# Packed q chunks, earlier loads of the TSSA and FFN weights, and the FFN's negated maxima on ScalarE

### What is the reference?

```python
h = concat(cls, patches(x) @ W + b, txt)                # 37 + 77 tokens
# attention, 16 heads of 16 channels, causal
q, k, v = split(layernorm(h) @ Wqkv + bqkv)
h += softmax(q k^T / 4 + causal) v @ Wproj + bproj
# mixture of 8 experts, the best two for each token
h += sum_e weight[t, e] * (gelu(ln(h) @ W1[e] + b1[e]) @ W2[e] + b2[e])
# TSSA, 16 heads
w = ln(h) @ qkv_w.T
s = sum(normed(w, over tokens) ** 2, over a head's channels) * temp
pi = softmax(s, over heads)
h += (-w * pi / (1 + dots(pi, w * w))) @ out_w.T + out_b
# sparse FFN
x = ln(h)
score_out, score_in = (softmax(gelu(batch_norm(conv(x))) @ lin_w.T + lin_b) for each of two branches)
top32_out, top32_in = (each score where it is among the row's 32 largest, else 0)
h += (x @ weight) * top32_out + (x * top32_in) @ weight + bias
```

### Which lines change?

- Projection: GpSimd packs the 16 real q columns of two heads into one chunk of 32 (WQP); VectorE packs the biases alike. There are 8 q chunks in place of 16. VectorE adds the bias and writes the pair to the even head's place, and a stream shuffle writes the same rows, with the two halves of each 32 partitions swapped, to the odd head's place. The order on TensorE is k/v, q pair, k/v.
- Attention: the first group reads QA and KVA without a copy; GpSimd copies the second group's at the start of the stage.
- The loads of the TSSA and FFN weights move from TSSA's block to the list stage, behind the load of the second expert; their tiles are allocated for the whole kernel. An unused semaphore of the token stage is dropped (not shown).
- FFN: ScalarE negates the row maxima, ahead of its exponentials.

The diff, cut to its core (the waits on the TSSA loads have a new name on all engines, shown once):

```diff
@@ allocations @@
+        AW = sb("tssa_w", [128, KT, C])
...
+        FB = sb("ffn_bias", [T, C])
...
+            WQP = psb("wq_pairs", [128, KT, NH // 2, 32])
+            BQO = psb("bq_odd", [128, NH])
+            BQP = psb("bq_pair", [128, NH // 2])
@@ attention projection, gpsimd @@
                         pool.wait_ge(v_frame_set, 1)
                         pool.memset(VS[:, :, :, HD:HD + 1], 1.0).then_inc(v_frame_set, 1)
                         pool.wait_ge(attn_w_loaded, 16 * n_loads)
+                        for o in range(2):
+                            pool.tensor_copy(WQP[:, :, :, o * HD:o * HD + HD], WQ[:].rearrange("p k (n o r) -> p k n o r", o=2, r=32)[:, :, :, o, 0:HD]).then_inc(odd_w_made, 1)
                         for g in range(G):
                             pool.wait_ge(xn_ready, g * GB + GB)
                             hs = H[:, g * GB:g * GB + GB, :]
@@ attention projection, scalar @@
                             act.activation(KVA[:].rearrange("p g (t c) -> p g t c", c=NH)[:, :, :, c], bank[c % 2][:, 0:GT].rearrange("p (g t) -> p g t", t=T),
                                            ACT.Identity, bias=BKV[:, c:c + 1]).then_inc(kv_made, 1)
                         act.wait_ge(kv_made, NH)
-                        act.activation(KV[:], KVA[:, 0, :], ACT.Copy).then_inc(kv_copied, 1)
-                        act.wait_ge(kv_copied, 1)
@@ attention projection, vector @@
                         dve.wait_ge(consts_loaded, 16)
                         dve.tensor_copy(IB[:], ID[:])
                         dve.tensor_copy(MK[:], MF[:]).then_inc(mask_made, 1)
-                        for c in range(NH):
-                            dve.wait_ge(q_in_psum, c + 1)
-                            dve.tensor_scalar(QA[:].rearrange("p g (t c) -> p g t c", c=NH)[:, :, :, c], bank[2 + c % 2][:, 0:GT].rearrange("p (g t) -> p g t", t=T),
-                                              BQ[:, c:c + 1], None, ALU.add).then_inc(q_made, 1)
+                        swap = [(r + HD) % 32 for r in range(32)]
+                        dve.stream_shuffle(BQO[:], BQ[:], swap).then_inc(odd_b_made, 1)
+                        dve.wait_ge(odd_b_made, 1)
+                        dve.tensor_tensor(BQP[:], BQ[:, 0::2], BQO[:, 1::2], ALU.add).then_inc(odd_b_made, 1)
+                        dve.wait_ge(odd_b_made, 2)
+                        for n in range(NH // 2):
+                            dve.wait_ge(q_in_psum, n + 1)
+                            qa = QA[:].rearrange("p g (t c) -> p g t c", c=NH)
+                            dve.tensor_scalar(qa[:, :, :, 2 * n], bank[2 + n % 2][:, 0:GT].rearrange("p (g t) -> p g t", t=T),
+                                              BQP[:, n:n + 1], None, ALU.add).then_inc(q_made, 1)
+                            dve.wait_ge(q_made, 2 * n + 1)
+                            dve.stream_shuffle(qa[:, :, :, 2 * n + 1], qa[:, :, :, 2 * n], swap).then_inc(q_made, 1)
                         dve.wait_ge(q_made, NH)
-                        dve.tensor_copy(Q[:], QA[:, 0, :]).then_inc(q_copied, 1)
-                        dve.wait_ge(q_copied, 1)
                         dve.wait_ge(mask_made, 1)
@@ attention projection, tensor @@
                                 mm.then_inc(xnT_in_psum, 1)
                         pe.wait_ge(attn_w_loaded, 16 * n_loads)
                         pe.wait_ge(xnT_ready, G * KT)
-                        for c in range(NH):
-                            for w, first, in_psum, emptied in ((WKV, 0, kv_in_psum, kv_made), (WQ, 2, q_in_psum, q_made)):
-                                if c >= 2:
-                                    pe.wait_ge(emptied, c - 1)
-                                for k in range(KT):
-                                    for j in range(GB):
-                                        mm = pe.matmul(bank[first + c % 2][32 * j:32 * j + 32, 0:GT], w[:, k, c * 32:c * 32 + 32],
-                                                       XTA[:, k, j].rearrange("p g t -> p (g t)"), start=k == 0, stop=k == KT - 1)
-                                mm.then_inc(in_psum, 1)
+
+                        def chunk(into, w, in_psum):
+                            for k in range(KT):
+                                for j in range(GB):
+                                    mm = pe.matmul(into[32 * j:32 * j + 32, 0:GT], w[:, k], XTA[:, k, j].rearrange("p g t -> p (g t)"),
+                                                   start=k == 0, stop=k == KT - 1)
+                            mm.then_inc(in_psum, 1)
+
+                        for n in range(NH // 2):
+                            if n:
+                                pe.wait_ge(kv_made, 2 * n - 1)
+                            chunk(bank[0], WKV[:, :, n * 64:n * 64 + 32], kv_in_psum)
+                            if n >= 2:
+                                pe.wait_ge(q_made, 2 * n - 3)
+                            else:
+                                pe.wait_ge(odd_w_made, 2)
+                            chunk(bank[2 + n % 2], WQP[:, :, n, :], q_in_psum)
+                            if n:
+                                pe.wait_ge(kv_made, 2 * n)
+                            chunk(bank[1], WKV[:, :, n * 64 + 32:n * 64 + 64], kv_in_psum)
@@ attention, gpsimd @@
                 @block.gpsimd
                 def _(pool):
-                    with pool.Fori(1, G) as g:
+                    pool.tensor_copy(Q[:], QA[:, 1, :]).then_inc(qkv_copied, 1)
+                    pool.tensor_copy(KV[:], KVA[:, 1, :]).then_inc(qkv_copied, 1)
+                    with pool.Fori(2, G) as g:
                         after(pool, s_in_psum, g * 16)
-                        pool.tensor_copy(Q[:], QA[:, bass.ds(g, 1), :].rearrange("p a n -> p (a n)")).then_inc(q_copied, 1)
-                        pool.tensor_copy(KV[:], KVA[:, bass.ds(g, 1), :].rearrange("p a n -> p (a n)")).then_inc(kv_copied, 1)
+                        pool.tensor_copy(Q[:], QA[:, bass.ds(g, 1), :].rearrange("p a n -> p (a n)")).then_inc(qkv_copied, 1)
+                        pool.tensor_copy(KV[:], KVA[:, bass.ds(g, 1), :].rearrange("p a n -> p (a n)")).then_inc(qkv_copied, 1)
@@ attention, tensor @@
                 @block.tensor
                 def _(pe):
                     def scores(g, q):
+                        qt, kvt = (QA[:, 0, :], KVA[:, 0, :]) if isinstance(g, int) else (Q[:], KV[:])
                         for b in range(GB):
                             if q or not isinstance(g, int):
                                 pe.wait_ge(s_shifted, g * 16 + 4 * q - 3 + b)
...
                             for b in range(GB):
-                                mm = pe.matmul(bank[b][0:T, h * T:h * T + T], Q[32 * b:32 * b + HD, r:r + T],
-                                               KV[32 * b:32 * b + HD, r:r + T], start=False, stop=True, skip_group_check=True)
+                                mm = pe.matmul(bank[b][0:T, h * T:h * T + T], qt[32 * b:32 * b + HD, r:r + T],
+                                               kvt[32 * b:32 * b + HD, r:r + T], start=False, stop=True, skip_group_check=True)
                                 if h == HQ - 1:
                                     mm.then_inc(s_in_psum, 1)
                     def transpose_v(g, late):
+                        kvt = KVA[:, 0, :] if isinstance(g, int) else KV[:]
                         for q in range(NQ):
                             if q >= 2:
                                 pe.wait_ge(v_ready, g * NQ + q - 1)
...
                                 pe.wait_ge(pT_ready, g * 16)
                             for h in range(HQ):
                                 r = (HQ * q + h) * T
-                                mm = pe.transpose(bank[4 + q % 2][0:T, h * 128:h * 128 + 128], KV[:, r:r + T], ID[:, :])
+                                mm = pe.transpose(bank[4 + q % 2][0:T, h * 128:h * 128 + 128], kvt[:, r:r + T], ID[:, :])
                             mm.then_inc(vT_in_psum, 1)
...
                                 mm.then_inc(proj_in_psum, 1)
                     def body(g, late):
-                        pe.wait_ge(q_copied, g + 1)
-                        pe.wait_ge(kv_copied, g + 1)
+                        if late:
+                            pe.wait_ge(qkv_copied, g * 2)
                         scores(g, 0)
                         transpose_v(g, late)
                         if late:
@@ list stage, sync @@
                     def _(sp):
                         sp.dma_start(x_rows[0:B * T, :].rearrange("(b t) c -> t b c", t=T), XG[:]).then_inc(rows_stored, 16)
                         load_expert(sp, 1, 1)
+                        for dst, src in ((AW, tssa_w), (OW, out_w), (OB, out_b), (TM, temp), (HO, head_of), (HTO, head_to)):
+                            sp.dma_start(dst[:], src).then_inc(tssa_loaded, 16)
+                        for dst, src in ((CC, conv_col), (CM, conv_mask), (CB, conv_b), (GA, gamma), (BE, beta), (LW, lin_w), (LB, lin_b), (FW, ffn_w), (FB, ffn_bias)):
```

(51 more changed lines are left out.)

### What does the profiler show before the change?

The page is one execution under the profiler, slowest core; times in us unless marked ns, Lnnn a source line. Parts: engine busy times, 40 slices in busy tenths (PEclk is TensorE's granted clock), DMA queues, the critical chain, the costliest instruction groups (busy, mean ns, idle before and its releaser), DMA issues. The chain is left out here.

```text
span 825.9 us, 15714 instructions
## 1 busy us (share of the span) xinstructions
PE 645.8 (78%) x4678; PEld 494.6 (60%) x4679; DVE 392.9 (48%) x1093; ACT 375.7 (45%) x889; POOL 223.6 (27%) x257
## 2 busy tenths in 40 slices
PE   6569987878775513999999999999069668998774
PEld 5444455656564513988998999888036345655442
DVE  0463356757675392111211111111452686699994
ACT  0033346555653142656655665555133635444442
POOL 0031001010100012333434344334040814165554
PEclk9789969999999555999999999999578588866665
DMA  7120000000001541154224522712410000000000
GB/s 204 81 80 2 2 1 2 1 2 0 0 0 45 209 175 20 32 143 143 38 43 136 147 33 51 233 34 33 126 38 1 0 1 0 2 17 17 17 17 23
DMA packets 25328, 44.34 MB, mean 54 GB/s; under 512 B 4643, under 2 KB 20731, under 8 KB 23132
## 3 DMA queue, kind: packets, MB, share of 16 engines
q1 hardware_dynamic: 18718, 34.72, 12.6%
q0 software_dynamic: 6576, 9.19, 6.6%
HBM read 33.51 MB, written 10.38 MB: 53 GB/s over the span
## 5 line engine op out<-in xcount | busy, mean ns | idle before, releaser
L898 PE MATMUL bank<-gathered_T,w 128*128 128x128 f32 x1056 | 128.2, 280 | 9.2 <-issue 8.2
L898 PEld LDWEIGHTS bank<-gathered_T,w 128*128 128x128 f32 x1056 | 126.2, 196 | 13.6 <-issue 10.4
L907 PE MATMUL bank<-w,hidden 128*128 128x256 f32 x528 | 124.9, 379 | 0.0
L846 ACT ACTIVATE hidden<-bank,b 128x128 f32<-128x128 f32 x264 | 95.1, 367 | 28.2 <-PE bank L898 12.1
L907 PEld LDWEIGHTS bank<-w,hidden 128*128 128x128 f32 x528 | 95.2, 190 | 10.2
L871 DVE TENSOR_TENSOR expert_out<-bank,b 128x256 f32<-128x256 f32 x33 | 14.0, 425 | 154.5 <-PE bank L907 124.3
L807 POOL DMA_INDIRECT h_rows<-weighted,scatter_tokens x34 | 54.3, 1598 | 37.0 <-DVE weighted L873 36.1
L339 DVE TENSOR_REDUCE row_max<-bank 114x4 f32<-114x456 f32 x64 | 39.9, 624 | 26.1 <-PE bank L393 26.1
L846 ACT ACT_TABLE_LOAD x33 | 42.3, 1283 | 21.9 <-issue 19.2
L298 ACT ACTIVATE probs<-probs 114x456 f32<-114x456 f32 x64 | 37.4, 584 | 22.2 <-DVE probs L343 22.0
L418 PE MATMUL bank<-identity,probs 114*114 114x114 f32 x256 | 37.0, 285 | 9.0 <-ACT probs_T L303 9.0
(11 more groups left out here) (216 smaller groups left out, 1153.0 us busy)
## 6 DMA issues: line engine op xcount, KB each, us to landing
w<-in_w SPq DMA_DIRECT2D x16, 1024.0 KB, 7.1
patches_T<-in_patches SPq DMA_DIRECT2D x3, 768.0 KB, 21.4
x_rows<-moe_rows SPq DMA_DIRECT2D x1, 1881.0 KB
h<-in_h_base SPq DMA_DIRECT2D x1, 1824.0 KB
h_rows<-h SPq DMA_DIRECT2D x1, 1824.0 KB
h<-h_rows SPq DMA_DIRECT2D x4, 456.0 KB
out<-out_tile SPq DMA_DIRECT2D x16, 114.0 KB
b<-in_b SPq DMA_DIRECT2D x8, 128.0 KB, 7.2
```

Source lines behind the costliest of these rows:

```text
L846: act.activation(HB[:, i, :], bank[i % 4][:, at:at + 128], ACT.Gelu, bias=B1[:, s, i:i + 1]).then_inc(hid_ready, 1)
L898: mm = pe.matmul(bank[i % 4][:, at:at + 128], W1[:, s, k, i * 128:i * 128 + 128], GXT[:, k, :], start=k == 0, stop=k == KT - 1)
L907: mm = pe.matmul(bank[5][:, 0:C], HB[:, i, :], W2[:, s, i, :], start=i == 0, stop=i == HT - 1)
```

### How long did it take before?

| | us |
|---|---|
| median of three runs (lowest to highest) | 836.72 (833.0 to 837.35) |
| the profiled execution, own time | 828.85 |
| the profiled execution, span | 825.9 |

### Did it help?

New time over old: 0.9678, so faster.

The changed kernel takes 812.91 us, the median of four runs (804.89 to 817.7), against 837.04 us before (833.0 to 841.82). The ratio is 0.9678, 95% interval 0.9581 to 0.9774: faster, by 24 us between the medians and by 27 us of 837 by the ratio. The ratios leave out a run that took over 1.5% longer than the fastest of its kernel (817.7 us here, 821.78 us in the last experiment); the medians keep it. The profiled execution took 804.89 us with a span of 802.6.

The account below looks back on a forecast made before the run. Each part was priced in its own stage: TensorE bounds the projection, a weight load delays TSSA's start, VectorE bounds the FFN. Gains of 13, 5 and 9 us sum to 27, giving 809 us, 8 in 10 between 800 and 822.

Parts of the forecast that it names:

- 13 us: Projection: eight fewer q chunks at 1.53 us save 12.2 us, the first group's two copies about 1 us; together 13 us.
- The shuffle hides: Projection: VectorE's shuffle per pair hides up to some 3.5 us, as a pair lasts 4.6 us against the bias add's 1.04.
- The way to a slower kernel, a shuffle of 9 us: Projection: VectorE would bound it at 80 us instead of 49, kernel about 853 us; slower by over 0.5% given 0.03.
- TSSA, 5 us: TSSA's start: early loads end TensorE's wait for weights; 5 of 6.5 us counted, later groups still awaiting h rows.
- The FFN, 9 us: FFN: sixteen VectorE negations held 0.85 us by GpSimd, 13.6 us; two thirds counted, 9 us, as TensorE nearly fills some steps.
- The rival, 818 us, with the wait moved to the reciprocal: FFN: the wait for GpSimd only moves to VectorE's reciprocal, giving 818 us; no chance of its own stated.
- The sum: Whole kernel: gains in projection, TSSA and FFN total 27 us, giving 809 us.

Follow-up runs that it names:

- the last experiment: The changed kernel with the TSSA and FFN weight loads put back at the start of TSSA's block: 816.19 us against 837.53 before, ratio 0.9743.

### Why was the prediction right?

The main cause of the gain is the projection: it went from 52.06 to 39.26 us, 12.8 us, because TensorE, its bound before and after, has 24 chunks of 1.53 us in place of 32. The forecast counted 13 us: 12.2 for the chunks, which came, and about 1 us for the first group's copies, of which 0.56 came (the gap before the attention's first matmul went from 2.88 to 2.32 us), because the last shuffle ends 1.8 us after the last matmul. With the packing alone and the copies kept, the stage took 40.56 us. In five executions without the change it took 52.05 or 52.06, in two with it 39.25 or 39.26.

- *The shuffle hides.* Forecast as up to some 3.5 us of room beside a pair's three chunks. It took 2.19 to 2.32 us, and with the bias add 3.2 us of the 4.6; only the last pair's shows. The way to a slower kernel, a shuffle of 9 us, did not come.
- *TSSA, 5 us.* The last weight load held TensorE's first transposes until 11.53 us after the stage's first statistics; with the loads early they start after 5.15 us. Of these 6.4 us the stage kept 4.1 (89.7 to 85.6 us) beside the other parts, and all of it with the loads alone (83.2). The forecast took 1.5 us off because later groups would wait for rows of h to land; with the loads alone nothing of the gain was lost, so that reason failed. The changed kernel's loss goes with the clock: TensorE's 224 matmul records of the stage were busy 60.55 us at a mean granted clock of 0.72, against 58.65 us at 0.73 before and 58.07 at 0.75 with the loads alone. With the loads put back late in the changed kernel the stage took 89.8 us. The loads cost nothing that shows where they went: lists and experts took 306.8 us before and 306.3 after.
- *The FFN, 9 us.* The step was that VectorE's negation is held until GpSimd's subtraction ends, sixteen times 0.85 us, and that about two thirds of these 13.6 us come back, the rest going to waits for TensorE. From the first row maxima to the last the FFN went from 100.0 to 92.5 us and the tail behind them from 23.2 to 22.2, 8.6 us together. The hold is shown: negating by TENSOR_REDUCE, still on VectorE, took 155 ns in every step, most of them while the subtraction ran, and the stretch took 95.8 us; negating by TENSOR_TENSOR took 758 ns in the median and 161 where no GpSimd operation was met, and gained nothing. The size came out partly by luck, from two errors that cancel. The sixteen negations took 11.2 us and not 13.6, since the first four met no subtraction (169 to 430 ns). And TensorE took no third of it: from the fifth step on the changed kernel's VectorE no longer waits for the logits, and a step (one sequence) is 0.89 us shorter in the mean (5.83 to 5.93 us against 6.65 to 6.88), all that the forecast counted for a negation. With ScalarE negating alone it waits in three later steps, 1.4 us together. What this pair of traces loses, 2.2 us, lies in the first steps, where VectorE waits for the logits in all executions, with the FFN unchanged as well (8.2 to 8.5 us of idle time from the first maxima to the last in three of these, 6.1 in the profile before, 8.8 in the changed kernel). Against those three, whose stretch took 101.5 to 101.7 us, the changed kernel's is 9 us shorter.
- *The rival, 818 us, with the wait moved to the reciprocal.* It did not happen: the reciprocals took 143 to 153 ns from the second step on, most of them during the subtraction.
- *The sum.* Forecast 27 us, 809 us; the ratio gives 27 us of 837, the medians 24, 812.9 us. By stages the two traces give 12.8 + 4.1 + 8.6 = 25.5 us, and 1.7 us before the projection, less 3.6 us in routing. The start of the projection lies between 55.6 and 58.7 us in the eight traces, so its 1.7 us are no sure gain. Routing wasn't in the forecast, and 3.2 of its 3.6 us need no cause in the change: three kernels whose code up to the FFN is that of the kernel before took 26.1 us for it as well, at a mean granted clock of 0.53 to 0.54, against 0.64 and 0.58 in the two executions that took 23.0 us, one of the kernel before and one with the loads alone. The other 0.4 us stand in both traces without the first group's copies (26.56 and 26.55); no run explains them.

The Trainium skill, "SBUF — State Buffer", section "Who interferes with whom", says that a VectorE instruction with two SBUF inputs contends with a GpSimd instruction that reads SBUF, that tensor_scalar can through its two-port modes, and that tensor_reduce on trn2 and instructions with a single SBUF input outside those modes don't. The traces agree: 770 ns for TENSOR_SCALAR and 758 for TENSOR_TENSOR in the median, 155 for TENSOR_REDUCE and 143 to 147 for the changed kernel's reciprocal against the same subtraction. Which mode the TENSOR_SCALAR ran in no trace shows. The expectation that TENSOR_TENSOR would be free of the wait was wrong by this section.

One thing stays open. The three parts timed alone gave 1.1% (with the copies kept), 0.2% and 0.6%, 1.9% together, and the whole gave 3.2% with an interval of a point on either side. The stages add up: in the changed kernel with the loads put back late, 12.8 + 8.6 = 21.4 us of them stand beside a ratio of 0.9743, 21.5 us of 837.5. The parts timed alone don't: the early loads show 6.5 us in the trace's stage, and their time (833.67 against 833.82 us) allows at most 5.5.

### What carries over to other kernels?

Where one engine is the bound of a stage at a steady pace, count its instructions: eight chunks fewer were worth eight times the pace, and the work that moved to another engine was free as long as it fit beside them. On VectorE, a tiny operation that ends whenever GpSimd's neighbouring one ends is in a wait, not at work. Give it another form or another engine: here TENSOR_REDUCE and the reciprocal ran through, while TENSOR_SCALAR, which reads one tensor too, waited. Compare a stage only with the spread that the same code shows elsewhere: here attention alone moved by 7 us between executions of identical code (151.5 to 158.2), as much as a part of the change, and a wait that seemed to grow by 4 us, from 9.9 to 13.8, was 12.5 to 12.6 in three kernels without that part.

### What did the runs show of the hardware that was not expected?

- TENSOR_TENSOR on a 114x2 tile waited for GpSimd's TENSOR_TENSOR like TENSOR_SCALAR did (758 and 770 ns in the median), TENSOR_REDUCE with a negated output never (154 to 156 ns).
- VectorE's MATCH_REPLACE8 on 114x256 float32 took 403 to 404 ns in the median in the four executions in which the negation waits for GpSimd, and 408 to 409 in the four in which it doesn't. Why was not found.
- The bf16 cast of the attention's mask took 2.58 us before, while GpSimd was adding the projection's bias, and 0.59 us in the changed kernel, where GpSimd was copying weights first and the addition came later.
- A stream shuffle of 128x456 float32, read and written at steps of 64 bytes, took 2.25 us in the median, against 1.03 us for the bias add with the same output and its input in PSUM.
- The routing stage shows two durations, 22.95 or 22.97 us in two executions and 26.14 to 26.56 in six, three of them with the projection's code of before; TensorE's 96 matmul records were busy 15.16 us in the first two and 18.34 in the six.
